# A Mamba scan with mixture-of-experts layer: a step's two sums in four 64x64 quarters of TensorE, small work placed anew

## The chip, the cores and the metric

The kernel runs on one core of a Trainium2 chip. The metric is the device time of one execution in microseconds, lower is better.

## The reference

A selective scan (Mamba) block with residual and layer norm, and then a mixture-of-experts layer with expert-choice routing, residual and layer norm. Input x is 8 x 2048 x 256 float32; the inner width is 512, 16 states per channel. Cut to what matters:

```python
proj = x @ W_in
u, z = jnp.split(proj, 2, axis=-1)
uc = silu(causal_depthwise_conv(u, conv_w, conv_b))
dt_r, Bm, Cm = jnp.split(uc @ W_x, [32, 48], axis=-1)
dt = softplus(dt_r @ W_dt + b_dt)
A = -exp(A_log)
# over the tokens t, with a state h of 512 x 16:
h = exp(dt_t * A) * h + (dt_t * uc_t) * Bm_t
y_t = sum over the 16 states n of h[:, n] * Cm_t[n]
y = (y + uc * D_param) * silu(z)
x = layernorm(x + y @ W_out)
# then: rms norm, router logits, each of 16 experts takes its 1024 best tokens,
# gelu MLP, weighted scatter-add, divide by the sum of gates, residual, layernorm
```

## The kernel before

The program has a scan phase (`mamba_phase`), the experts' phase and a last layer norm. The change touches only the scan phase. It works in 32 chunks of 512 tokens (four blocks q = 0 to 3 of 128 tokens), and each chunk in N = 16 steps, one per state n. The 512 channels are four tiles m = 0 to 3 of 128 partitions, so that a chunk's state is `h[128 channels, m, 512 tokens]`. In a step:

- POOL (`drive`, L939) multiplies dt*u by the row of B for state n into `h`.
- ACT (`decay`, L645) makes exp(dt * A) in `da_ps` for each m; two of these fit into PSUM.
- DVE (`scan`, L812) runs the recurrence along the tokens, once per m, in place in `h`, and `carry` (L818) keeps the last column.
- PE (`turn_h`, L430) transposes the finished `h` of the step before, block by block in the order TURN = (2, 0, 3, 1), into `hT_ps[tokens, channels]`: bank 0 for blocks 2 and 3, bank 1 for blocks 0 and 1. Each bank holds one block at a time, so block 3 waits until block 2 has been read.
- Blocks 0 and 1: DVE (`add_h`, L828) multiplies by C and adds to `yT`.
- Blocks 2 and 3: ACT (`scale_h`, L655) multiplies by C into `chT`, and PE (`sum_h`, L436) adds it to `sum_ps[tokens, block, channels]` in PSUM, as a product with the identity matrix: one matmul of 512 columns per block and step. `under` (L414) starts these sums of a chunk with uc * D, and ACT's `copy_sum` (L667) copies them to `yT` at the chunk's end.

Beside this regular work each engine has small work for the neighbouring chunks: on PE the input projection `u` (L359) and `z` (L375), the convolution (`conv`, L367, diagonal matrices), the projection `x` to B, C and dt (L384), its turning (`c`, `turn_c`, L393) and the dt product (`project_dt`, L399), the transposes of y (`turn_y`, L443), the output projection (`out`, L452), the router (`route`, L467); on ACT their copies out of PSUM, silu and softplus; on DVE the gating with silu(z) (`gate`, L834), the residual (`add_residual`, L840), the norm's statistics and the router's softmax (`logits`, L854).

Each engine's order is written out by hand, in program order. The regular work of a step is fixed, and the tables at the top of the file (PE_AT, ACT_AT, DVE_AT, POOL_AT) say after which part of which step each piece of small work comes: 5.3 is step 5, after its 0.3 mark. On PE a step was, with `others(at)` issuing what the table has there:

```python
turn_h(s, slot, 2)
turn_h(s, slot, 0)
others(n + 0.0)
turn_h(s, slot, 3)
sum_h(s, 2, n == 0)
others(n + 0.3)
sum_h(s, 3, n == 0)
turn_h(s, slot, 1)
others(n + 0.6)
```

All small work on PE shares the two banks of `f_ps`. Waits (`Signal.wait_ge`) stand in the program order of the engine, so that what is behind a waiting instruction waits too.

## Time and profile before

| | us |
|---|---|
| median of 3 runs | 5610.65 |
| lowest, highest | 5607.6, 5620.83 |
| the profiled execution | 5598.56 |
| its span, first to last instruction | 5596.8 |
| PE busy (share of the span) | 4967.8 (89%) |
| DVE busy | 3839.6 (69%) |
| POOL busy | 3592.8 (64%) |
| ACT busy | 3468.2 (62%) |

The mean granted TensorE clock was 0.915. Busy times are unions of the instructions' times; a float32 matmul leaves two records on PE, a transpose one, each with a weight load (PEld). PE's records overlap in the profile, since their ends are modelled: what tells PE's pace is the distance from start to start.

### The profile page before, as it was taken

Reading aid. Unit: us, or ns where it says so; the run is one execution under the profiler, and the core shown is the slowest. Engines: PE = TensorE matmul, PEld = TensorE weight load, DVE = VectorE, ACT = ScalarE, POOL = GpSimd, SP = SyncE. Lnnn points to the kernel's source line nnn. Section 1 sums busy time; section 2 is a strip of 40 time slices with the busy share of each in tenths; the row PEclk is TensorE's granted clock in tenths of the full one; section 3 lists DMA queues with packets and bytes.
Section 4 is the critical chain, followed back from the end, with each engine's and each line's share of the span. In section 5 each row is a group of like instructions: output and inputs, shape, how many; then the busy total and the mean of one; then the engine's idle time right before and its main releaser. Section 6 shows DMA issues by size and latency. Waiting matters only on the chain. (4 is left out here: it accounts for less than half of the span.)

```text
span 5596.8 us, 73711 instructions
## 1 busy us (share of the span) xinstructions
PE 4967.8 (89%) x22137; PEld 3181.5 (57%) x22137; DVE 3839.6 (69%) x5162; ACT 3468.2 (62%) x5546; POOL 3592.8 (64%) x1266
## 2 busy tenths in 40 slices
PE   6999999999999999999999999999239999999960
PEld 3555555555555555555555555555127777777740
DVE  2898889888888988888888988898551111111117
ACT  3788888888887888877778887788002222222224
POOL 3788888788877888877888877887003333323321
PEclk8999999999999999999999999999558889888885
DMA  1111122111221111221112211112012222222239
GB/s 56 51 58 58 53 69 65 59 56 53 62 74 52 56 59 58 66 62 58 50 58 62 68 56 59 51 57 66 24 42 56 47 60 58 61 52 53 55 85 299
DMA packets 186495, 355.80 MB, mean 64 GB/s; under 512 B 17028, under 2 KB 155844, under 8 KB 165236
## 3 DMA queue, kind: packets, MB, share of 16 engines
q1 hardware_dynamic: 144628, 299.66, 16.9%
q0 software_dynamic: 24576, 34.68, 4.1%
q10 hardware_dynamic: 16896, 16.78, 0.9%
q8 instruction: 176, 2.88, 0.2%
q14 instruction: 219, 1.79, 0.1%
HBM read 262.23 MB, written 88.84 MB: 63 GB/s over the span
## 5 line engine op out<-in xcount | busy, mean ns | idle before, releaser
L939 POOL TENSOR_TENSOR sb_h<-sb_dtu,sb_b_row 128x2048 f32<-128x2048 f32 x512 | 2318.4, 4542 | 546.9 <-PE hT_ps L430 541.9
L812 DVE TENSOR_TENSOR_SCAN sb_h<-da_ps,sb_state,sb_h 128x512 f32<-128x512 f32 x1536 | 1909.4, 1272 | 121.1 <-ACT da_ps L645 101.8
L645 ACT ACTIVATE da_ps<-sb_dt,sb_a_neg 128x512 f32<-128x512 f32 x2050 | 1391.7, 688 | 171.3 <-DVE sb_h L812 150.5
L430 PEld LDWEIGHTS hT_ps<-sb_ident,sb_h 128*128 128x128 f32 x8208 | 993.8, 143 | 809.9 <-issue 465.7
L430 PE MATMUL hT_ps<-sb_ident,sb_h 128*128 128x128 f32 x8208 | 1199.6, 279 | 119.2 <-ACT sb_chT L655 94.0
L436 PE MATMUL sum_ps<-sb_chT,sb_ident 128*128 128x512 f32 x2052 | 1124.3, 633 | 7.9 <-ACT sb_chT L655 7.4
L655 ACT ACTIVATE sb_chT<-hT_ps,sb_cT 128x512 f32<-128x512 f32 x1026 | 703.1, 685 | 377.9 <-PE hT_ps L430 372.8
L828 DVE SCALAR_TENSOR_TENSOR sb_yT<-hT_ps,sb_cT,sb_yT 128x512 f32<-128x512 f32 x1026 | 752.7, 734 | 123.9 <-PE hT_ps L430 119.8
L812 DVE TENSOR_TENSOR_SCAN sb_h<-da_ps,sb_h 128x512 f32<-128x512 f32 x512 | 607.5, 1212 | 171.4 <-POOL sb_h L939 101.9
L1435 POOL DMA_INDIRECT rows_acc<-sb_give,sb_idx x128 | 305.4, 2386 | 396.8 <-ACT sb_give L1339 320.1
L1425 POOL DMA_INDIRECT sb_rows<-rows_table,sb_idx x128 | 122.7, 958 | 661.7 <-DVE sb_idx L1380 475.6
L367 PE MATMUL f_ps<-sb_u,sb_conv_d 128*128 128x512 f32 x1088 | 536.0, 593 | 0.0
L436 PEld LDWEIGHTS sum_ps<-sb_chT,sb_ident 128*128 128x128 f32 x2052 | 337.5, 198 | 328.2 <-ACT sb_chT L655 223.5
L1292 PE MATMUL o_ps<-sb_w,sb_hT 128*128 128x256 f32 x2048 | 479.2, 399 | 0.0
L1339 ACT ACTIVATE sb_give<-sb_yb,sb_gates 128x256 f32<-128x256 f32 x128 | 58.1, 501 | 660.1 <-DVE sb_yb L1398 660.1
L1292 PEld LDWEIGHTS o_ps<-sb_w,sb_hT 128*128 128x128 f32 x2048 | 412.8, 202 | 62.1 <-issue 0.5
L1280 PE MATMUL h_ps<-sb_xeT,sb_w 128*128 128x512 f32 x1024 | 442.6, 593 | 0.2
L1378 DVE COPY sb_where_f<-list_ps 128x8 f32<-128x8 f32 x16 | 2.7, 167 | 578.8 <-PE list_ps L1255 578.8
L1329 ACT ACTIVATE sb_hT<-h_ps,sb_b 128x512 f32<-128x512 f32 x256 | 209.4, 818 | 263.7 <-PE h_ps L1280 263.7
L1398 DVE TENSOR_TENSOR sb_yb<-o_ps,sb_b 128x512 f32<-128x512 f32 x64 | 44.3, 692 | 467.6 <-PE o_ps L1292 467.6
L1280 PEld LDWEIGHTS h_ps<-sb_xeT,sb_w 128*128 128x128 f32 x1024 | 193.3, 190 | 238.6 <-issue 238.3
L1255 PEld LDWEIGHTS list_ps<-sb_where,sb_hot_lo 128*128 128x128 bf16 x2048 | 281.3, 306 | 22.7 <-DVE sb_where L1371 15.7
(154 smaller groups left out, 5756.3 us busy)
## 6 DMA issues: line engine op xcount, KB each, us to landing
sb_b_row<-b_rows SPq DMA_DIRECT2D x130, 1024.0 KB, 5.4
sb_w<-in_W SPq DMA_DIRECT2D x32, 1024.0 KB, 6.4
rows_table<-sb_row SPq DMA_DIRECT2D x33, 544.0 KB
sb_xT<-in_xT SPq DMA_DIRECT2D x34, 512.0 KB, 4.2
rows_acc<-sb_zeros SPq DMA_DIRECT2D x33, 514.0 KB, 7.3
sb_xk<-in_x SPq DMA_DIRECT2D x33, 512.0 KB, 4.0
rows_x<-sb_xk SPq DMA_DIRECT2D x33, 512.0 KB
sb_acc_f<-rows_acc SPq DMA_DIRECT2D x32, 514.0 KB, 6.1
```

The lines of the kernel that those rows point to most:

```text
L367: mm = pe.matmul(front("conv", m), conv_d[:, m, k, :], u[:, m, k:k + CH], start=k == 0, stop=k == TAPS - 1, skip_group_check=True)
L430: t = pe.transpose(hT_ps[:, 0 if q in ON_ACT else 1, m * P:(m + 1) * P], h[:, slot, m, q * P:(q + 1) * P], ident[:])
L436: pe.matmul(sum_ps[:, q - 2, :], ident[:], chT[:, q - 2, :], start=False, stop=last, skip_group_check=True).then_inc(summed.sem, 1)
L645: act.activation(da_ps[:, m % 2, :], dt[:, slot, m, :], ACT.Exp, scale=a_neg[:, m, n:n + 1]).then_inc(decayed.sem, 1)
L655: act.activation(chT[:, q - 2, :], hT_ps[:, 0, :], ACT.Copy, scale=cT[:, slot, q, n:n + 1]).then_inc(scaled.sem, 1)
L812: dve.tensor_tensor_scan(h[:, n % 4, m, :], da_ps[:, m % 2, :], h[:, n % 4, m, :], before, ALU.mult, ALU.add).then_inc(scanned.sem, 1)
L828: dve.scalar_tensor_tensor(yT[:, slot, q, :], hT_ps[:, 1, :], cT[:, slot, q, n:n + 1], yT[:, slot, q, :], ALU.mult, ALU.add).then_inc(adde ...
L939: pool.tensor_tensor(h[:, n % 4], dtu[:, slot], b_row[:, n // GN % 2, n % GN, :].unsqueeze(1).to_broadcast([P, M, CH]), ALU.mult).then_inc ...
L1255: mm = pe.matmul(list_ps, hot_lo[:].rearrange("p i b j -> p i (b j)")[:, :, ck], where[:].rearrange("p a i b j -> p (a i) (b j)")[:, :, ck ...
L1280: mm = pe.matmul(h_ps[:, n % 2, 0:HW], w1[:, par, k, f * P:(f + 1) * P], xeT[:, par, k, hf * HW:(hf + 1) * HW], start=k == 0, stop=k == KD ...
L1292: mm = pe.matmul(o_ps[:, n % 2, q % 2, :], hT[:, f, q * P:(q + 1) * P], w2[:, par, f, :], start=f == 0, stop=f == FT - 1)
L1435: pool.indirect_dma_start(out=d["acc"], out_offset=bass.IndirectOffsetOnAxis(ap=idx[:, par, q:q + 1], axis=0), in_=give[:, par, q, :], in_ ...
```

## The change

`sum_h` now does both blocks at once. It waits for both scaled copies and issues four matmuls, each on 64 rows and 64 columns of the array: tokens 0 to 63 of the blocks 2 and 3 go to the lower and upper half of bank 0 of `sum_ps`, tokens 64 to 127 of both to the halves of bank 1. So a bank of `sum_ps` holds the same token half of two blocks. `under` fills the banks in this order (eight matmuls with 64 columns of weights each instead of four with 128), and `turn_y` undoes it when it writes the transposes. `summed` counts one per step instead of two, and ACT's `scale_h` and `copy_sum` wait for the whole. The sum of block 2 no longer stands ahead of the 0.3 mark; the quarters stand behind it. The four tables are new. The diff, cut by renamed line positions only:

```diff
@@ -15,16 +15,16 @@
-PE_AT = dict(x=(0.0, 0.3, 0.6, 1.6), c=2.0, dt=(2.0, 2.0, 2.3, 3.6), under=(1.0, 1.3), y=(2.6, 3.0, 3.6, 3.6),
-             out=(4.6, 5.0, 5.6, 5.6), u=(6.0, 6.0, 6.0, 6.3, 6.6, 6.6, 6.6, 7.0), conv=(7.6, 7.6, 8.0, 8.3, 8.6,
-             9.0, 9.3, 9.6, 10.0, 10.0, 10.3, 10.6, 11.0, 11.3, 11.6, 11.6), xn=(12.0, 12.0), route=13.3,
-             logits=15.0, z=(12.6, 12.6, 12.6, 13.0, 13.6, 13.6, 13.6, 14.6), skip=(15.0, 15.0))
-ACT_AT = dict(sum=(0.3, 0.3), x=1.6, c=1.8, dt=(2.0, 2.6, 2.8, 3.6), exp=(2.6, 3.8, 4.3, 4.6), ln=5.6, halo=6.0,
-              u=(6.0, 6.3, 7.0, 7.6), conv=(8.3, 10.0, 11.6, 11.8), silu=13.6, x1=(6.6, 8.0, 9.0, 10.6), row=(7.8,
-              8.8, 9.0, 11.3), xn=(12.3, 12.6), z=(12.8, 13.0, 14.3, 14.8), skip=(15.0, 15.3), exps=14.3,
-              logits=15.6, probs=15.3)
-DVE_AT = dict(gate=(3.0, 3.6, 4.0, 4.0), add=(5.3, 5.6), norm=6.0, logits=13.3, probs=15.0)
-POOL_AT = dict(dt=(8, 9, 12, 12, 13, 15), root=8)
+PE_AT = dict(x=(0.0, 0.3, 0.3, 0.6), c=1.6, dt=(1.6, 2.0, 2.3, 3.0), under=(1.0, 1.3), y=(2.6, 3.0, 3.6, 4.3),
+             out=(4.3, 5.3, 5.6, 5.6), u=(6.0, 6.0, 6.0, 6.3, 6.6, 7.0, 7.0, 7.3), conv=(7.6, 8.0, 8.3, 8.6, 8.6,
+             9.0, 9.3, 9.6, 10.0, 10.3, 10.6, 10.6, 11.0, 11.0, 11.3, 11.6), xn=(12.0, 12.0), route=12.3,
+             logits=14.6, z=(12.6, 12.6, 13.0, 13.0, 13.3, 13.6, 14.0, 14.3), skip=(14.6, 14.6))
+ACT_AT = dict(sum=(0.6, 1.0), x=1.0, c=1.6, dt=(1.8, 2.3, 2.6, 3.3), exp=(3.0, 3.3, 4.6, 5.6), ln=5.8, halo=0.8,
+              u=(6.3, 6.6, 7.0, 7.6), conv=(9.6, 10.3, 11.3, 11.8), silu=12.6, x1=(6.8, 6.8, 7.3, 9.0), row=(7.6,
+              9.6, 10.6, 11.0), xn=(12.0, 12.3), z=(12.8, 13.3, 13.8, 14.6), skip=(14.6, 14.8), exps=13.8,
+              logits=15.8, probs=15.3)
+DVE_AT = dict(gate=(2.6, 3.3, 4.0, 4.0), add=(5.6, 6.0), norm=6.0, logits=12.6, probs=14.0)
+POOL_AT = dict(dt=(10, 10, 11, 12, 13, 15), root=8)
 class Count:
@@ -101,6 +101,7 @@
     TURN = (2, 0, 3, 1)
+    HP = P // 2
     ON_ACT, ON_DVE = (2, 3), (0, 1)
     uses = sorted((at, k, j, name) for k, name in enumerate(("x", "c", "dt", "u", "conv", "y", "out", "z", "skip", "xn",
@@ -185,6 +186,7 @@
         weights_in, set_up, a_ready = sem("weights_in"), sem("set_up"), sem("a_ready")
         zeroed, waited, pool_waited, sp_waited = sem("zeroed"), sem("waited"), sem("pool_waited"), sem("sp_waited")
+        pe_waited = sem("pe_waited")
         xT_in, xk_in, stored = signal("xT_in", 16), signal("xk_in", 16), signal("stored", 48, 1)
         b_stored, b_in = signal("b_stored", 16), signal("b_in", 16, 1)
@@ -200,7 +202,7 @@
         driven, decayed = signal("driven", 1, 1), signal("decayed", M)
         scanned, carried = signal("scanned", M, 1), signal("carried", 1, N)
         turned = signal("turned", Q, 4, 1)
-        added, scaled, summed = signal("added", 2, 2, 1), signal("scaled", 2, 2, 1), signal("summed", 2, 2, 1)
+        added, scaled, summed = signal("added", 2, 2, 1), signal("scaled", 2, 2, 1), signal("summed", 1, 2, 1)
         under_made, sum_copied = signal("under_made", 2), signal("sum_copied", 2)
         skipped, skip_copied = signal("skipped", 2), signal("skip_copied", 2)
@@ -410,9 +412,12 @@
             def under(c, slot, q):
                 sum_copied.wait_ge(pe, c, q - 2)
-                for m in range(M):
-                    mm = pe.matmul(sum_ps[:, q - 2, m * P:(m + 1) * P], uc[:, slot, m, q * P:(q + 1) * P], d_diag[:, m, :],
-                                   start=m == 0, stop=False, skip_group_check=True)
+                for block in range(2):
+                    at = (2 + block) * P + (q - 2) * HP
+                    for m in range(M):
+                        mm = pe.matmul(sum_ps[block * HP:(block + 1) * HP, q - 2, m * P:(m + 1) * P],
+                                       uc[:, slot, m, at:at + HP], d_diag[:, m, :],
+                                       start=m == 0, stop=False, skip_group_check=True)
                 mm.then_inc(under_made.sem, 1)
             def turn_h(s, slot, q):
@@ -431,16 +436,23 @@
                                      h[:, slot, m, q * P:(q + 1) * P], ident[:])
                 t.then_inc(turned.sem, 1)
-            def sum_h(s, q, last):
-                scaled.wait_ge(pe, s, q - 2)
-                pe.matmul(sum_ps[:, q - 2, :], ident[:], chT[:, q - 2, :], start=False, stop=last,
-                          skip_group_check=True).then_inc(summed.sem, 1)
+            def sum_h(s, last):
+                scaled.wait_ge(pe, s)
+                pe.sem_inc(pe_waited, 1)
+                for half in range(2):
+                    rows = slice(half * HP, (half + 1) * HP)
+                    for block in range(2):
+                        mm = pe.matmul(sum_ps[block * HP:(block + 1) * HP, half, :], ident[rows, rows], chT[rows, block, :],
+                                       start=False, stop=last, skip_group_check=True)
+                mm.then_inc(summed.sem, 1)
             def turn_y(c, slot, m):
                 out = bank("y", c, m, [(added, step(c, -1), None), (sum_copied, c, None)])
+                halves = out[:, 2 * P:].rearrange("p (a b i) -> p b a i", a=2, b=2)
                 for q in range(Q):
-                    t = pe.transpose(out[:, q * P:(q + 1) * P], yT[:, slot, q, m * P:(m + 1) * P], ident[:])
+                    t = pe.transpose(out[:, q * P:(q + 1) * P] if q in ON_DVE else halves[:, q - 2],
+                                     yT[:, slot, q, m * P:(m + 1) * P], ident[:])
                 t.then_inc(y_turned.sem, 1)
             def output(c, slot, j, half):
@@ -539,9 +551,8 @@
                     turn_h(s, slot, 0)
                     others(n + 0.0)
                     turn_h(s, slot, 3)
-                    sum_h(s, 2, n == 0)
                     others(n + 0.3)
-                    sum_h(s, 3, n == 0)
+                    sum_h(s, n == 0)
                     turn_h(s, slot, 1)
                     others(n + 0.6)
@@ -550,8 +561,7 @@
             s = step(final, -1)
             for q in TURN:
                 turn_h(s, 3, q)
-            for q in ON_ACT:
-                sum_h(s, q, True)
+            sum_h(s, True)
             for m in range(M):
                 turn_y(final, 1, m)
             for j in range(2):
@@ -651,7 +661,7 @@
                 if n == 0:
                     c_copied.wait_ge(act, c)
                 turned.wait_ge(act, s, TURN.index(q))
-                summed.wait_ge(act, s + -1, q - 2)
+                summed.wait_ge(act, s + -1)
                 act.activation(chT[:, q - 2, :], hT_ps[:, 0, :], ACT.Copy,
                                scale=cT[:, slot, q, n:n + 1]).then_inc(scaled.sem, 1)
@@ -662,7 +672,7 @@
             def copy_sum(c, slot, q):
-                summed.wait_ge(act, step(c, -1), q - 2)
+                summed.wait_ge(act, step(c, -1))
                 y_turned.wait_ge(act, c + -2)
                 act.activation(yT[:, slot, q, :], sum_ps[:, q - 2, :], ACT.Copy).then_inc(sum_copied.sem, 1)
```

How this moves instructions is shown at two places. `L52` and `ISA` rows are the waits and the counting for them. The first place is PE in step 1 of a chunk (the second of the sixteen), from its first transposes: `hT_ps<-sb_ident,sb_h` are transposes, `f_ps<-sb_uc,sb_w_x` the projection x, `sum_ps<-sb_d_diag,sb_uc` the product of `under`. Before:

```order
L430 MATMUL hT_ps<-sb_ident,sb_h 128x128 x8
L52 REGISTER_ALU
L414 MATMUL sum_ps<-sb_d_diag,sb_uc 128x128 x4
L52 REGISTER_ALU
L430 MATMUL hT_ps<-sb_ident,sb_h 128x128 x4
L436 MATMUL sum_ps<-sb_chT,sb_ident 128x512
L414 MATMUL sum_ps<-sb_d_diag,sb_uc 128x128 x4
L52 REGISTER_ALU
L436 MATMUL sum_ps<-sb_chT,sb_ident 128x512
L430 MATMUL hT_ps<-sb_ident,sb_h 128x128 x4
L384 MATMUL f_ps<-sb_uc,sb_w_x 128x512
```

Now:

```order
L435 MATMUL hT_ps<-sb_ident,sb_h 128x128 x8
L52 REGISTER_ALU
L418 MATMUL sum_ps<-sb_d_diag,sb_uc 64x128 x8
L52 REGISTER_ALU
L435 MATMUL hT_ps<-sb_ident,sb_h 128x128 x4
L418 MATMUL sum_ps<-sb_d_diag,sb_uc 64x128 x8
L52 REGISTER_ALU
L445 MATMUL sum_ps<-sb_chT,sb_ident 64x512 x4
L435 MATMUL hT_ps<-sb_ident,sb_h 128x128 x4
L52 REGISTER_ALU
L395 MATMUL f_ps<-sb_ident,sb_rest 128x16 x4
L401 MATMUL f_ps<-sb_rest,sb_w_dt 128x512
```

The sum of block 2 has gone from between the transposes of block 3 and the second `under`; the four quarters stand together behind it; and the last piece of x has given its place to the turning of C and a piece of dt, which before came in step 2.

The second place is DVE at the end of step 5 and the beginning of step 6: `sb_h<-da_ps,sb_h` are scans, `sb_yT<-hT_ps` the additions of blocks 0 and 1, `sb_xk<-f_ps` the output projection added to the residual. Before:

```order
L812 SCALAR_TENSOR_TENSOR sb_h<-da_ps,sb_h 128x512
L52 REGISTER_ALU
L840 TENSOR_TENSOR sb_xk<-f_ps,sb_xk 128x512
L812 SCALAR_TENSOR_TENSOR sb_h<-da_ps,sb_h 128x512
L52 REGISTER_ALU x2
L828 SCALAR_TENSOR_TENSOR sb_yT<-hT_ps,sb_cT,sb_yT 128x512
L818 TENSOR_REDUCE sb_state<-sb_h 128x4
L840 TENSOR_TENSOR sb_xk<-f_ps,sb_xk 128x512
L52 REGISTER_ALU x2
L812 SCALAR_TENSOR_TENSOR sb_h<-da_ps,sb_h 128x512 x2
L846 BN_STATS sb_stats<-sb_xk 128x6 x4
```

Now:

```order
L822 SCALAR_TENSOR_TENSOR sb_h<-da_ps,sb_h 128x512 x2
L52 REGISTER_ALU x2
L838 SCALAR_TENSOR_TENSOR sb_yT<-hT_ps,sb_cT,sb_yT 128x512
L828 TENSOR_REDUCE sb_state<-sb_h 128x4
L52 REGISTER_ALU
L850 TENSOR_TENSOR sb_xk<-f_ps,sb_xk 128x512
L52 REGISTER_ALU x2
L822 SCALAR_TENSOR_TENSOR sb_h<-da_ps,sb_h 128x512 x2
L850 TENSOR_TENSOR sb_xk<-f_ps,sb_xk 128x512
L856 BN_STATS sb_stats<-sb_xk 128x6 x4
```

Each of the two additions to the residual stands one or two scans later than before; the products that they take stand on PE where they stood, but for one piece that went from 4.6 to 4.3 and one from 5.0 to 5.3.

## Rows read from the trace of the kernel before

**Rows 1.** The page: busy us, share of the span, instructions.

```profile
PE 4967.8 (89%) x22137; PEld 3181.5 (57%) x22137; DVE 3839.6 (69%) x5162; ACT 3468.2 (62%) x5546; POOL 3592.8 (64%) x1266
```

**Rows 2.** Stretches (scan, rest): length, busy PE PEld DVE ACT POOL, PEclk, DMA share, GB/s.

```profile
118.20:3905.10 3786.90, 3611.17 (x16365) 2193.99 (x16365) 3335.90 (x4152) 3041.55 (x4881) 3102.68 (x959) 0.97 0.19 59
3905.10:5597.00 1691.90, 1278.89 (x5603) 953.72 (x5602) 491.95 (x981) 390.08 (x615) 463.41 (x296) 0.80 0.29 74
```

**Rows 3.** The same view, steps 0, 2, 5, 7, 11, 13, 14 of one chunk, its sum.

```profile
1542.14:1548.78 6.64, 6.64 (x23) 3.48 (x22) 6.07 (x7) 4.42 (x8) 1.57 (x2) 0.83 0.73 230
...
1554.90:1563.04 8.14, 7.91 (x40) 4.29 (x39) 6.25 (x9) 7.42 (x14) 4.52 (x2) 1.00 0.72 196
...
1577.26:1587.14 9.88, 9.88 (x54) 7.74 (x53) 7.23 (x11) 7.79 (x10) 7.23 (x2) 1.00 0.27 106
...
1594.84:1601.36 6.52, 6.52 (x28) 3.58 (x27) 6.05 (x10) 5.89 (x10) 6.52 (x2) 1.00 0.01 3
...
1621.22:1627.27 6.05, 6.05 (x28) 3.55 (x26) 5.95 (x10) 4.96 (x8) 6.05 (x2) 1.00 0.00 0
...
1633.59:1642.30 8.71, 8.71 (x45) 5.69 (x45) 6.50 (x11) 7.49 (x10) 8.71 (x3) 1.00 0.01 2
1642.30:1651.30 9.00, 6.68 (x30) 3.56 (x29) 5.95 (x9) 8.73 (x15) 8.77 (x3) 1.00 0.64 176
...
sum 115.89, PE 110.92 PEld 67.28 DVE 102.06 ACT 94.34 POOL 94.14; mean PE 6.93 PEld 4.20 DVE 6.38 ACT 5.90 POOL 5.88
```

**Rows 4.** Waits of DVE in the scan phase: us in total, times, longest.

```profile
DVE sb_h L812 <- ACT da_ps L645: 149.8, 121, 3.1
DVE sb_yT L828 <- PE hT_ps L430: 118.1, 166, 3.9
DVE sb_xk L840 <- PE f_ps L452: 78.7, 32, 2.6
DVE sb_lg_wide L854 <- PE f_ps L467: 52.3, 32, 1.7
```

**Rows 5.** PE in order of time: start, us from first start to last end.

```profile
1502.84 0.60 PE L430 MATMUL hT_ps<-sb_ident,sb_h 128*128 128x128 f32 x4
1503.28 1.02 PE L436 MATMUL sum_ps<-sb_chT,sb_ident 128*128 128x512 f32 x2
1504.14 1.02 PE L367 MATMUL f_ps<-sb_u,sb_conv_d 128*128 128x512 f32 x2
1505.00 1.02 PE L436 MATMUL sum_ps<-sb_chT,sb_ident 128*128 128x512 f32 x2
1505.85 0.60 PE L430 MATMUL hT_ps<-sb_ident,sb_h 128*128 128x128 f32 x4
```

**Rows 6.** PE in order of time, from the turning of C to dt.

```profile
1432.64 0.70 PE L393 MATMUL f_ps<-sb_ident,sb_rest 32*128 32x16 f32 x5
1433.08 0.69 PE L399 MATMUL f_ps<-sb_rest,sb_w_dt 32*128 32x512 f32 x1
1433.19 0.48 PE L393 MATMUL f_ps<-sb_ident,sb_rest 32*128 32x16 f32 x3
```

**Rows 7.** PE in step 2 of the chunk of rows 3, and a weight load.

```profile
1558.12 0.66 PE L430 MATMUL hT_ps<-sb_ident,sb_h 128*128 128x128 f32 x4
1558.62 1.02 PE L436 MATMUL sum_ps<-sb_chT,sb_ident 128*128 128x512 f32 x2
1559.57 1.12 PE L399 MATMUL f_ps<-sb_rest,sb_w_dt 32*128 32x512 f32 x2
1560.62 1.13 PE L436 MATMUL sum_ps<-sb_chT,sb_ident 128*128 128x512 f32 x2
...
1558.51 0.30 PEld L436 LDWEIGHTS sum_ps<-sb_chT,sb_ident 128*128 128x128 f32 x2
```

**Rows 8.** ACT and DVE in order of time, the step of rows 5.

```profile
1503.56 0.69 ACT L655 ACTIVATE sb_chT<-hT_ps,sb_cT 128x512 f32<-128x512 f32 x1 [0.29 <-PE hT_ps L430]
...
1506.64 0.73 DVE L828 SCALAR_TENSOR_TENSOR sb_yT<-hT_ps,sb_cT,sb_yT 128x512 f32<-128x512 f32 x1
```

## The prediction

> **What bounds the kernel now.** I read, in this order, the page's busy times, the busy time by stretches, the waits, and the instructions in order of time.
>
> The page says where the weight lies [rows 1]: PE (TensorE) is busy for 89% of the span, DVE (VectorE) for 69%. The busy time by stretches separates the scan phase [rows 2]: 3786.90 us of the 5596.8, with PE 3611.17, DVE 3335.90, POOL 3102.68 and ACT 3041.55. Everything after it (1691.90 us) is untouched by the change. There are 512 steps of the scan, in 32 chunks, so a chunk lasts 3786.90/32 = 118.3 us on average.
>
> One chunk step by step [rows 3] shows a DVE-bound pattern with bumps. A step in which DVE hardly waits takes 6.05 us (step 11). DVE sat idle for 115.89 - 102.06 = 13.8 us of this chunk, and above all in four steps: 2 (8.14 - 6.25 = 1.9 us), 5 (2.65), 13 (2.2) and 14 (3.05). In steps 5, 7, 11 and 13 PE's busy time is the whole step. So neither engine is the bound alone: PE is so full that work beside the regular rhythm makes DVE wait. The waits of DVE in the phase say the same [rows 4]: 118.1 us for transposed blocks, 78.7 for the output projection, 52.3 for the router's product, 249 us behind PE; 149.8 us behind ACT's decay factors.
>
> ACT causes most of the step-14 bump itself: it is busy 8.73 of the 9.00 us there [rows 3], with the two silus and their table loads. The change does not remove that.
>
> **What the quarters remove and add.** In a step before, the two sums are 4 PE records of 512 columns (a float32 matmul is two records). Records follow each other at 0.43 us: the first sum starts at 1503.28, the next work at 1504.14, the second sum at 1505.00, the next at 1505.85 [rows 5]. So 0.86 + 0.85 = 1.71 us.
>
> Now four matmuls of 64 rows by 64 columns, 8 records, each still streaming 512 columns. Three prices decide.
>
> First, overlap. No row has a 64x64 quarter. The nearest is where PE goes from L393 (rows 32 to 63 of the array) to L399 (rows 96 to 127): the L399 record starts at 1433.08, and three records of L393, earlier in the program, start at 1433.19 and after, inside its 0.69 us [rows 6]. So two pieces of the array that share no rows do run at once, and a later one even overtakes. I take it that this holds for all four quarters: the array time falls from four records to two, 2 x 0.43 = 0.86 us. Bounds: only quarters with different rows overlap, 4 x 0.43 = 1.72 us; none overlap, 3.44 us.
>
> Second, the weight loads. Eight must be issued before the last record can run. A 128-column load of a float32 matmul takes 0.11 us until the next may follow (x2 take 0.30 with 0.19 each) [rows 7], and the first load of the 32-row pair costs 0.10 (1.12 against 1.02), so I take it that the price goes by columns. With 64 columns I take half, 0.055; the bounds are 0.11, and 0 for loads fully hidden. At 0.055 the last quarter's first load is issued at 6 x 0.055 = 0.33, its record streams from 0.385, and with two records it ends at 0.385 + 0.86 = 1.24 us. At 0.11 it streams from 0.77 and ends at 1.63.
> The Trainium skill, "TensorE: Matmul & The Clock Gate", section "LDWEIGHTS (loading the stationary operand)", says that a load's time goes with its columns, not its rows; by its figure 64 columns would be an estimated 53 ns.
>
> Third, the change of the array's shape. From full-width to 32-row work PE pays twice [rows 7]: L399 starts at 1559.57, 0.52 us after the last L436 record (1559.05) instead of 0.43, and its pair takes 1.12 us instead of 1.02, since its first load is not hidden. The 0.09 is the change of shape; the load is counted above already. On the way back L436 starts 1.05 us after the pair's start (1560.62), of which the pair needs 0.53 + 0.43: 0.09 again; and a group of transposes behind such a restart takes 0.66 us instead of 0.60 [rows 7, 5]. Together 0.24 us per step.
>
> The sum is 1.24 + 0.24 = **1.48 us instead of 1.71**: 0.23 less per step, 16 x 0.23 = 3.7 us per chunk. Its bounds: 0.86 + 0.24 = 1.10 (0.61 less), and with slow loads 1.63 + 0.24 = 1.87 (0.16 more); without overlap it is a rival below.
>
> **The wait.** Before, the sum of block 2 lay between the transposes of block 3 and its scaled copy, and filled that time on PE: transposes at 1502.84, scaled by ACT from 1503.56 to 1504.25 [rows 5, 8]. Now all quarters wait for both copies. From the end of the transposes (0.44 us after their start) about 1.0 us must be filled by what stands at n+0.3. The table places at least one piece there (mostly 0.86 us) in fourteen of sixteen steps; steps 3 and 15 have none and are light for PE anyway. Behind the wait on PE stand the transposes of block 1, which DVE's second addition needs after its fourth scan. Before, they stood behind the same scaled copy and one sum of 0.86 us; now behind 1.48 us of quarters. I cost it at nothing: DVE takes those transposes at 1506.64, behind its scans, and PE could have them ready at 1504.25 + 1.48 + 0.60 = 1506.3 [rows 8]. If ACT's copy slips by more than 0.3 us, DVE waits; that cover is thin.
>
> **The product under the sums** (`under`) doubles from 16 to 32 records per chunk, of 128 columns in two shapes of 128x64. Before, eight records at a load's 0.11 [rows 7] were 0.87 us, twice. With overlap of the halves each is about 1.3, without it 1.73; and some 0.4 of shape changes: 1.3 to 2.1 us more per chunk, all in step 1, which also takes c and a dt piece (0.86 each) for its one x piece. Step 0 has four pieces of x instead of three (+0.86). PE's load over both, at 3.2 us of regular work a step, is near 15 us against DVE's 12.2, so the charge lies between 0 and 2.8 us. I take 1.0, since step 15 holds no small work on PE now and step 2 little.
>
> **The small work placed anew**, by the steps that have idle DVE time [rows 3]:
> - Step 2: the product x is ready a step earlier, c and the first dt move to 1.6; ACT's copy of c no longer stands before a scaled block. I take half of 1.9 us: 1.0.
> - Step 5: the second addition of the output moves from 5.6 to 6.0 on DVE, the first from 5.3 to 5.6, while the products stay. Their waits are 78.7/32 = 2.5 us a chunk [rows 4]; I take 1.4.
> - Steps 7 to 12 last 1633.59 - 1594.84 = 38.75 us together, against 6 x 6.05 = 36.3. Over steps 6 to 13 PE's load falls by one z piece that goes behind them, 0.86, and by 8 x 0.23: 2.7 us. I take 1.5, since DVE's own work caps the gain at 2.4 in steps 7 to 12.
> - Router: 12.3 and 12.6 instead of 13.3 and 13.3; of 52.3/32 = 1.6 us I take 0.4. Silu comes at 12.6 instead of 13.6: its 3 us move and stay.
>
> Sum per chunk: 1.0 - 1.0 - 1.4 - 1.5 - 0.4 = -3.3 us; times 32, **-106 us**. The profiled execution took 5598.56 us (span 5596.8), so 5493; the median of the runs is 12 us above it. Forecast **5505 us**. The unknown price of the quarters sets its own range: at 1.10 us PE gets 0.38 x 16 = 6.1 us a chunk more, of which perhaps a third shows (-65); at 1.87 it gets 6.2 less, of which half shows (+100). So 5440 to 5605.
>
> **Rivals.**
> 1. Quarters that share rows do not overlap, or work in program order. Then a step's quarters cost 1.72 + 0.11 + 0.24 = 2.07 us without column overlap. In strict order each quarter's first record starts only with the second of the one ahead: five records, 2.15 + 0.06 + 0.24 = 2.45. Over the forecast's 1.48 that is 9.4 or 15.5 us of PE per chunk. Between 9/16 of it (the steps 0, 1 and 6 to 12, that PE fills) and all of it shows: +170 to +300, or +280 to +495 us, hence 5675 to 5805, or 5785 to 6000. It decides from a price of about 1.9, where the half that shows eats the 106 us. For it: no row shows column pieces. Against it: the overtaking [rows 6]. Chance 15%. The same page of the Trainium skill ("Part 3: Packing small matmuls — row/col tiling") has matmuls strictly in program order in start and end, which would be the five-record case; here the L399 record that starts first contradicts it in the starts.
> 2. The gap between copy and sums is not filled, or PE's clock falls more. The granted clock was 0.83 in step 0 of the chunk shown and 1.00 after [rows 3]. Were another 10 us of each chunk at half clock (1.2 GHz for 2.4), PE would lose 5 us a chunk, +160 us: 5670. Chance 7%.
> 3. PE's relief is nothing beside ACT and DVE: the bumps only move. 5600 to 5620, 11%.
> 4. PE stops being the bound: of the 249 us behind PE nine tenths go: 5611 - 225 = 5385, 12%.
>
> The forecast has 55%. Faster: 55 + 12 = 67%; within 0.3% (17 us, about what a measurement here can tell): 10% of the third case; slower: 15 + 7 + 1 = 23%. The range 5400 to 5700 leaves out most of rival 4 and the dearer part of rival 1.
>
> **What would show it.** Right: L445's eight records in about 1.25 us, with starts of different quarters inside each other; 0.09 us on each side; DVE's waits for the output product under 40 us; a chunk of about 115 us; PE's busy time down by 100 us or more. Wrong: L445 records 0.43 us apart throughout; a new large wait of DVE's addition for the transposes; long waits of PE for chT with DVE idle behind them.

## The result, and the profile after

The changed kernel takes 5447.87 us (median of 4 runs, 5444.15 to 5453.0), against 5614.27 us for the kernel before in the same comparison: ratio 0.970, 95% interval 0.9685 to 0.9715. That is 166 us less. The forecast was 5505 us in a range of 5400 to 5700, and faster.

The page of the changed kernel, and below it the busy time by stretches of its scan phase and of all after it (columns as in rows 2), answer to [rows 1, 2]:

```profile
PE 4715.4 (87%) x24701; PEld 2928.3 (54%) x24701; DVE 3836.3 (70%) x5162; ACT 3436.3 (63%) x5546; POOL 3592.4 (66%) x1266
```

```profile
122.10:3754.40 3632.30, 3354.09 (x18929) 1939.05 (x18930) 3332.96 (x4154) 3013.85 (x4882) 3102.36 (x959) 0.98 0.20 62
3754.40:5448.00 1693.60, 1281.83 (x5604) 955.19 (x5603) 491.65 (x980) 385.87 (x614) 463.37 (x296) 0.80 0.29 74
```

In the profiled executions the scan phase is 154.6 us shorter (3786.90 to 3632.30), 4.8 us per chunk; the rest is the same within 2 us. (The whole differs there by 148 us and not by 166: the profiled execution of the kernel before took 5598.56 us, less than any other of it, with a granted clock of 0.915 where most others had 0.910 to 0.914.) PE's busy time in the phase fell by 257 us. DVE, ACT and POOL did the same work as before.

The quarters themselves, PE in order of time in step 9 of a chunk, and the weight loads of the same group:

```profile
1555.92 1.02 PE L369 MATMUL f_ps<-sb_u,sb_conv_d 128*128 128x512 f32 x2
1556.97 1.09 PE L445 MATMUL sum_ps<-sb_chT,sb_ident 64*64 64x512 f32 x8
1557.99 0.66 PE L435 MATMUL hT_ps<-sb_ident,sb_h 128*128 128x128 f32 x4
...
1556.94 0.24 PEld L445 LDWEIGHTS sum_ps<-sb_chT,sb_ident 64*64 64x64 f32 x8 [0.83 <-issue]
```

The same view, narrowed to the stretch of the first records of that group:

```profile
1556.97 0.66 PE L445 MATMUL sum_ps<-sb_chT,sb_ident 64*64 64x512 f32 x4
```

Four records of up to 0.64 us each fit into 0.66: four of the eight start within 0.02 us. The trace does not say which quarter a record belongs to. That these are one of each quarter is a reading, and e4 below, which has only two pieces of the array to use and starts two records at a time, supports it. The second four follow 0.45 to 0.5 us after the first record, and the next transposes start 1.02 us after it. The second convolution record starts at 1555.92 + 0.43 = 1556.35 and streams until 1556.78, so the quarters take 1557.99 - 1556.78 = 1.21 us here, and 0.06 more on the transposes behind: **1.27 us**, where the two sums cost 1.71.

Part of this is not the price of the quarters but a wait for ACT's second scaled copy, which ended at 1556.82:

```profile
1556.15 0.67 ACT L665 ACTIVATE sb_chT<-hT_ps,sb_cT 128x512 f32<-128x512 f32 x1
```

In step 5 of the same chunk that copy was ready 0.27 us earlier:

```profile
1526.79 1.89 PE L464 MATMUL f_ps<-sb_w_out,sb_sz 128*128 128x256 f32 x8
1528.61 1.09 PE L445 MATMUL sum_ps<-sb_chT,sb_ident 64*64 64x512 f32 x8
```

Eight records of 256 columns at 0.216 us stream until 1528.52, so the change of shape costs 0.09 us, and the quarters 0.09 + 1.02 + 0.06 = **1.17 us** when nothing is waited for. In 324 of the 512 steps the first record comes less than 0.2 us after the end of that copy, as in step 9.

DVE's waits in the phase answer to [rows 4]:

```profile
DVE sb_yT L838 <- PE hT_ps L435: 193.9, 132, 5.7
DVE sb_h L822 <- ACT da_ps L655: 58.8, 147, 1.3
```

The waits for the output product (78.7 us) and the router's (52.3) are gone from this list; that for the transposes grew from 118.1 to 193.9 us. The longest, 5.7 us, is in step 12 of a chunk. These are steps 0, 5 and 12 of one chunk and its sum, to be laid beside [rows 3]:

```profile
1489.98:1495.83 5.85, 5.62 (x27) 2.42 (x26) 5.85 (x8) 3.67 (x7) 5.16 (x2) 1.00 0.74 231
...
1525.79:1532.22 6.43, 6.36 (x38) 4.83 (x39) 6.43 (x10) 4.54 (x8) 5.61 (x2) 1.00 0.25 83
...
1572.38:1582.55 10.17, 7.96 (x50) 5.59 (x49) 6.38 (x11) 10.01 (x12) 10.17 (x4) 0.84 0.00 0
...
sum 113.05, PE 104.97 PEld 60.55 DVE 102.03 ACT 93.49 POOL 94.50; mean PE 6.56 PEld 3.78 DVE 6.38 ACT 5.84 POOL 5.91
```

Step 5 fell from 9.88 to 6.43 us; step 12 is the new long one, since the router's product and the silus, which stood in steps 13 and 14, meet there. Steps 12 to 14 together are as long as they were (24.65 us before and 24.66 now, means over all 32 chunks).

### The profile page after: what moved, and what is told of

It reads as the page before. It is cut to its first block and busy times, and to the rows that moved or that the text cites. A ratio compares the mean times of both kernels' runs of the same rounds, so it can differ in the third digit from the quotient of the medians.

```text
span 5448.4 us, 79296 instructions
## 1 busy us (share of the span) xinstructions
PE 4715.4 (87%) x24701; PEld 2928.3 (54%) x24701; DVE 3836.3 (70%) x5162; ACT 3436.3 (63%) x5546; POOL 3592.4 (66%) x1266
## 5 line engine op out<-in xcount | busy, mean ns | idle before, releaser
L655 ACT ACTIVATE da_ps<-sb_dt,sb_a_neg 128x512 f32<-128x512 f32 x2050 | 1411.5, 689 | 330.8 <-DVE sb_h L822 309.8
L435 PEld LDWEIGHTS hT_ps<-sb_ident,sb_h 128*128 128x128 f32 x8208 | 931.4, 142 | 971.8 <-issue 600.1
L435 PE MATMUL hT_ps<-sb_ident,sb_h 128*128 128x128 f32 x8208 | 1223.9, 282 | 100.6 <-ACT sb_chT L665 43.7
L445 PE MATMUL sum_ps<-sb_chT,sb_ident 64*64 64x512 f32 x4104 | 588.0, 642 | 67.2 <-ACT sb_chT L665 63.6
L445 PEld LDWEIGHTS sum_ps<-sb_chT,sb_ident 64*64 64x64 f32 x4104 | 117.6, 133 | 362.2 <-issue 361.2
L464 PE MATMUL f_ps<-sb_w_out,sb_sz 128*128 128x256 f32 x1056 | 250.9, 386 | 52.1 <-DVE sb_sz L844 52.1
```

The lines of the kernel that those rows point to most:

```text
L435: t = pe.transpose(hT_ps[:, 0 if q in ON_ACT else 1, m * P:(m + 1) * P], h[:, slot, m, q * P:(q + 1) * P], ident[:])
L445: mm = pe.matmul(sum_ps[block * HP:(block + 1) * HP, half, :], ident[rows, rows], chT[rows, block, :], start=False, stop=last, skip_group_ ...
L464: mm = pe.matmul(out[:, half * D:(half + 1) * D], sz[:, slot, m, q * P:(q + 1) * P], w_out[:, m, :], start=m == 0, stop=m == M - 1, skip_g ...
L655: act.activation(da_ps[:, m % 2, :], dt[:, slot, m, :], ACT.Exp, scale=a_neg[:, m, n:n + 1]).then_inc(decayed.sem, 1)
```

## The experiments

Twelve further kernels ran. The ratio is to the kernel before, beside which each ran. "Sums" says how often a step waits for the scaled copies, and how the sums are issued.

| | sums | tables | median us | ratio (95%) |
|---|---|---|---|---|
| before | two waits, full width | old | 5614 to 5619 | 1 |
| after | one wait, quarters | new | 5448 | 0.970 (0.9685 to 0.9715) |
| e1 | one wait, quarters | old | 5697 | 1.0145 (1.0129 to 1.0162) |
| e2 | two waits, full width | new | 5574 | 0.9923 (0.9907 to 0.9940) |
| e3 | one wait, full width | new | 5748 | 1.0224 (1.0207 to 1.0241) |
| e5 | one wait, full width | old | 5892 | 1.0489 (1.0471 to 1.0506) |
| e4 | one wait, column halves | new | 5901 | 1.0504 (1.0487 to 1.0522) |
| e6 | as e1, gaps filled | old | 5627 | 1.0021 (1.0008 to 1.0033) |
| e7 | as after, more PE work | new | 5805 | 1.0331 (1.0310 to 1.0352) |
| e8 | as after, sums behind the last transposes | new | 5497 | 0.9794 (0.9778 to 0.9811) |
| e9 | as after, `under` in turn | new | 5457 | 0.9721 (0.9708 to 0.9735) |
| e10 | as after, router later | changed | 5630 | 1.0024 (1.0012 to 1.0035) |
| e11 | as after, one gap filled | new | 5431 | 0.9677 (0.9665 to 0.9690) |
| e12 | e9 and e11, two gaps more | new | 5414 | 0.9635 (0.9622 to 0.9648) |

The busy time from the first scan to the end of the last is what the readings below use. Here are, in this order, before, after, e1, e2, e3, e5, e6, e9, e11 and e12; behind the length stand PE, PEld, DVE, ACT, POOL, and then the mean granted clock of TensorE:

```profile
118.20:3911.11 3792.91, 3616.84 (x16398) 2197.84 (x16398) 3341.84 (x4159) 3046.62 (x4893) 3102.68 (x959) 0.97 0.19 59
```

```profile
122.14:3759.85 3637.71, 3358.05 (x18958) 1941.51 (x18958) 3338.41 (x4159) 3019.09 (x4893) 3102.32 (x959) 0.98 0.20 62
```

```profile
118.38:4001.87 3883.49, 3462.18 (x18960) 2046.18 (x18960) 3361.95 (x4158) 3036.09 (x4893) 3102.11 (x959) 0.93 0.18 58
```

```profile
118.76:3885.99 3767.23, 3588.67 (x16396) 2194.96 (x16396) 3353.22 (x4159) 3022.46 (x4893) 3103.31 (x959) 0.98 0.19 59
```

```profile
119.95:4063.61 3943.66, 3659.59 (x16394) 2190.30 (x16395) 3359.59 (x4158) 3031.00 (x4893) 3105.97 (x959) 0.98 0.18 57
```

```profile
118.43:4207.81 4089.38, 3683.96 (x16396) 2217.37 (x16397) 3371.16 (x4158) 3039.99 (x4893) 3104.16 (x959) 0.96 0.17 55
```

```profile
118.01:3938.13 3820.12, 3587.98 (x19408) 2067.86 (x19408) 3357.11 (x4158) 3037.55 (x4893) 3102.93 (x959) 0.95 0.19 59
```

```profile
120.00:3764.87 3644.87, 3363.81 (x18958) 1936.45 (x18958) 3337.26 (x4159) 3016.24 (x4893) 3102.43 (x959) 0.97 0.20 62
```

```profile
119.94:3740.72 3620.78, 3386.93 (x19086) 1947.24 (x19086) 3338.84 (x4159) 3017.27 (x4893) 3102.23 (x959) 0.99 0.20 62
```

```profile
120.38:3720.57 3600.19, 3412.03 (x19214) 1937.21 (x19214) 3339.39 (x4159) 3015.79 (x4893) 3103.11 (x959) 0.99 0.20 62
```

In these traces the granted clock has two levels, half and full (1.2 and 2.4 GHz), so a mean of 0.97 means that 2 x 0.03 = 6% of the time was at the lower one. Length less PE's busy time is the time in which PE had nothing to do. The last column sums the stretches at 1.2 GHz in each trace's record of the clock, which is finer than the rounded mean (us, the same stretch):

| | scan phase | PE busy | PE idle | at 1.2 GHz |
|---|---|---|---|---|
| before | 3793 | 3617 | 176 | 228 |
| after | 3638 | 3358 | 280 | 163 |
| e1 | 3883 | 3462 | 421 | 525 |
| e2 | 3767 | 3589 | 179 | 147 |
| e3 | 3944 | 3660 | 284 | 157 |
| e5 | 4089 | 3684 | 405 | 289 |
| e6 | 3820 | 3588 | 232 | 348 |
| e9 | 3645 | 3364 | 281 | 242 |
| e11 | 3621 | 3387 | 234 | 106 |
| e12 | 3600 | 3412 | 188 | 106 |

Time at the lower level costs at most half of itself, by an estimate: a 512-column record of the sums lasts 0.59 us at the least in the kernel before, and 1.22 at the most, so PE's work there could have been done in half the time.

### Taking the change apart: e1, e2, e3 and e5

e1 is the changed kernel with the old tables, e2 the kernel before with the new ones. The edit of e1, cut to a part of two tables (all four go back; e2 has the reverse):

```diff
-PE_AT = dict(x=(0.0, 0.3, 0.3, 0.6), c=1.6, ...
+PE_AT = dict(x=(0.0, 0.3, 0.6, 1.6), c=2.0, ...
...
-ACT_AT = dict(sum=(0.6, 1.0), x=1.0, c=1.6, ...
+ACT_AT = dict(sum=(0.3, 0.3), x=1.6, c=1.8, ...
```

> The new sums in quarters, with the four tables of the kernel before. Theory A (the quarters make the gain, because PE gets about 0.46 us a step back): most of the 166 us, 100 us or more below the kernel before. Theory B (the new places of the small work make it): at most 50 us below, since the waits of DVE for the output product (79 us) and the router (52 us) stay. I expect 90 us below.

> The kernel before with the four new tables alone; the sums are two full-width matmuls, that of block 2 ahead of the 0.3 mark as before. Theory A: within 40 us of the kernel before. Theory B: 100 us or more below it. I expect 60 us below.

e3 and e5 keep the one wait but add in full width, with the new and the old tables. The edit of e3 against the changed kernel, cut to `sum_h`; `under` and `turn_y` also go back to the layout of before:

```diff
             def sum_h(s, last):
                 scaled.wait_ge(pe, s)
                 pe.sem_inc(pe_waited, 1)
-                for half in range(2):
-                    rows = slice(half * HP, (half + 1) * HP)
-                    for block in range(2):
-                        mm = pe.matmul(sum_ps[block * HP:(block + 1) * HP, half, :], ident[rows, rows], chT[rows, block, :],
-                                       start=False, stop=last, skip_group_check=True)
+                for block in range(2):
+                    mm = pe.matmul(sum_ps[:, block, :], ident[:], chT[:, block, :],
+                                   start=False, stop=last, skip_group_check=True)
                 mm.then_inc(summed.sem, 1)
```

> The changed kernel, but both sums are two full-width matmuls behind the one wait (layout, under and turn_y as before the change). It differs from the second run by the place of the sum of block 2 alone, and from the changed kernel by the quarters alone. If the array's time is what counts: about 0.46 us x 16 x 32 = 235 us of PE more than the changed kernel, of which half or more shows, so 110 to 230 us slower than it. If only the common wait helps, it is as fast as the changed kernel. Against the second run: 20 to 60 us slower if the gap between scaled copy and sums is badly filled, equal if it is filled.

> The four old tables, both sums as full-width matmuls behind the one wait. Against the kernel before it differs by the wait alone. With the new tables the wait cost 174 us and the quarters gave 300 back. If the old tables fill the time behind the transposes of block 3 worse (seven steps have nothing at the 0.3 mark, the new ones two), the wait costs more here: 5614 + 250 to 350, so 5870 to 5960. If the wait costs the same under both, 5790, and the quarters give only 90 us here.

Neither theory of e1 and e2 survives. The quarters with their one wait, in the old tables, made the kernel 79 us **slower** (5697 against 5618), the tables alone made it 44 us faster, and both together 166. The four corners and the two with the one wait show why. Going from two waits to one costs 5892.4 - 5616.7 = 276 us with the old tables, and 5748 - 5574 = 174 us with the new. The quarters give back 5892 - 5697 = 195 us with the old, and 5748 - 5448 = 300 with the new. So the new tables are worth 44 us with the old sums, and 249 us with the quarters.

The waits of PE over the whole scan phase in the two kernels with old tables, e5 and then e1, name the place:

```profile
PE sum_ps L440 <- ACT sb_chT L659: 239.9, 263, 7.5
```

```profile
PE sum_ps L445 <- ACT sb_chT L665: 231.1, 262, 7.5
```

Some 235 us of idle PE stand ahead of the sums, where the same list has 7.4 us for the kernel before and 63.4 for the changed one. Step 3 of e1 shows one of these waits: the old table has nothing at 3.3.

```profile
1603.91 0.66 PE L435 MATMUL hT_ps<-sb_ident,sb_h 128*128 128x128 f32 x4
1605.43 1.09 PE L445 MATMUL sum_ps<-sb_chT,sb_ident 64*64 64x512 f32 x8 [0.87 <-ACT sb_chT L665]
```

Seven steps of the old table have nothing there, two of the new.

That is not all of it. In e3 only 70.7 us of waits are listed ahead of the sums, and yet the one wait costs 174 us there. The rest is small and in most steps, behind a piece that does stand at the 0.3 mark, as in this step of e3 (PE, and then ACT's second scaled copy):

```profile
1704.99 1.02 PE L377 MATMUL f_ps<-sb_xT,sb_w_in 128*128 128x512 f32 x2
1706.03 1.96 PE L440 MATMUL sum_ps<-sb_chT,sb_ident 128*128 128x512 f32 x4
1707.82 0.60 PE L432 MATMUL hT_ps<-sb_ident,sb_h 128*128 128x128 f32 x4
...
1705.19 0.69 ACT L659 ACTIVATE sb_chT<-hT_ps,sb_cT 128x512 f32<-128x512 f32 x1 [1.21 <-PE hT_ps L432]
```

The piece streams until 1704.99 + 0.86 = 1705.85, the copy ends at 1705.88, and the sums start at 1706.03, 0.18 us late, though nothing changes its shape. They then take 1.79 us instead of 4 x 0.43 = 1.72. Where the copy was ready earlier, the sums of e3 start 0.43 us after the record before them, as without the wait, so the counting instruction that stands beside the wait in the diff (`sem_inc`) costs nothing by itself. In 392 of e3's 512 steps the sums start less than 0.2 us after the copy. The waits view misses these 0.18 us, since the modelled ends of the records before reach over them: they are in PE's busy time, which is 71 us more in e3 than in e2, beside 105 us more idle.

The table above also parts the 276 us of e5. Its profiled phase is 296 us longer than that of the kernel before: 229 us more idle PE, and 67 us more busy. The clock has a small part in it, 61 us more at the lower level, worth at most 31. In e2 it may have a large one: its 82 us less at the lower level are worth up to 41 of the 44 us gained. That the new tables gain anything else with the old sums is not shown.

### Which quarters overlap: e4

```diff
-                        mm = pe.matmul(sum_ps[block * HP:(block + 1) * HP, half, :], ident[rows, rows], chT[rows, block, :],
+                        mm = pe.matmul(sum_ps[block * HP:(block + 1) * HP, half, :], ident[:, rows], chT[:, block, :],
                                        start=False, stop=last, skip_group_check=True)
```

> The changed kernel, with the sums as four matmuls of 128 rows by 64 columns (rows of the identity that are zero take part), same result and places. Only two pieces can run at once. If column pieces overlap as row pieces do: four records' time, 1.72 + 0.17 + 0.15 = 2.0 us a step instead of about 1.25, 12 us of PE a chunk, so 150 to 350 us slower than the changed kernel. If column pieces do not overlap: 3.44 us and more, 700 us or more slower.

PE in order of time, in step 9 of a chunk, and the stretch of the first records alone:

```profile
1733.22 1.94 PE L445 MATMUL sum_ps<-sb_chT,sb_ident 128*64 128x512 f32 x8
1735.08 0.66 PE L435 MATMUL hT_ps<-sb_ident,sb_h 128*128 128x128 f32 x4
```

```profile
1733.22 0.65 PE L445 MATMUL sum_ps<-sb_chT,sb_ident 128*64 128x512 f32 x2
```

Column pieces overlap by pairs: the eight records take 1735.08 - 1733.22 = 1.86 us, four times 0.43 and a little, where the quarters take 1.02. So the overlap of the quarters is that of columns and of rows. The kernel is 5901 - 5448 = 453 us slower, above the 150 to 350 that I expected: the 0.84 us of a step times 512 are 430 us, and all of it shows.

### Is PE still the bound: e7

```diff
+            def fill():
+                pe.matmul(sum_ps[:, 0, :], zeros[:, 0:P], conv_d[:, 0].rearrange("p k i -> p (k i)"),
+                          start=False, stop=False, skip_group_check=True)
...
                     turn_h(s, slot, 1)
+                    if n >= 2:
+                        fill()
                     others(n + 0.6)
```

> The changed kernel with one useless full-width matmul (0.86 us) after the transposes of block 1 in steps 2 to 15: 12 us of PE work more a chunk, 385 us in all. If PE still bounds it: 230 us or more slower. If DVE and ACT bound it now: at most 120 us slower. I expect 200.

385 us of useless PE work made it 357 us slower: 93% of it shows. PE still bounds the changed kernel. For another 0.86 us on PE, a step gets 0.80 us longer.

### What the gaps cost beside their own time: e6, e11, e9 and e12

`fill` is that of e7. e6 is e1 with it ahead of the wait in the seven steps without work at the 0.3 mark; e11 is the changed kernel with two of them in step 12, ahead of the router's product:

```diff
                     others(n + 0.3)
+                    if n in (3, 4, 5, 7, 12, 14, 15):
+                        fill()
                     sum_h(s, n == 0)
```

```diff
                     turn_h(s, slot, 3)
+                    if n == 12:
+                        fill()
+                        fill()
                     others(n + 0.3)
```

> The first run (quarters, old tables) with one useless full-width matmul (zero weights, adds nothing) ahead of the wait in the seven steps that have nothing at the 0.3 mark. It adds 7 x 0.86 = 6 us of PE work a chunk, mostly where PE idled. Theory C (the first run is slow because PE idles long enough there for the granted clock to fall, 16.5 us a chunk at half clock against 6.8): half-clock time falls below 8 us a chunk and the time by 30 to 120 us, although work is added. Theory D (it is slow because of the wait itself): equal or slower by up to 60 us.

> The changed kernel with two useless full-width matmuls (zero weights, 1.72 us) in step 12, ahead of the router's product, where PE waits 2.2 us for ACT. If the idle time is what lets the granted clock fall in step 12 (4.1 us a chunk at half clock), that falls below 1.5 us a chunk and the time by 10 to 60 us, with the same program otherwise. If the many short matmuls of the router do it, or the fall costs nothing there: within 10 us.

e6 does 6 us more PE work per chunk than e1 and is 70 us faster. The granted clock went from 0.93 to 0.95 over the phase, from 525 us at the lower level to 348, which is 16.4 and 10.9 us a chunk. The time fell by what theory C gives; the time at the lower level fell, but not below the 8 us a chunk that it named. Steps 2, 3 and 4 of a chunk, first in e1, then in e6 (length, PE, PEld, DVE, ACT, POOL, clock):

```profile
1591.96:1602.51 10.55, 9.89 (x44) 5.08 (x42) 6.26 (x9) 9.04 (x16) 4.53 (x2) 0.68 0.56 152
1602.51:1609.55 7.04, 4.78 (x30) 2.54 (x29) 7.04 (x12) 4.61 (x8) 6.13 (x2) 0.98 0.00 0
1609.55:1617.43 7.88, 6.68 (x37) 5.32 (x38) 7.34 (x11) 5.68 (x10) 2.95 (x2) 0.79 0.01 2
```

```profile
1568.98:1578.41 9.43, 8.73 (x44) 4.78 (x43) 6.25 (x9) 8.63 (x16) 4.51 (x2) 0.82 0.63 171
1578.41:1585.45 7.04, 5.55 (x32) 2.73 (x30) 7.04 (x12) 5.19 (x9) 6.23 (x2) 0.98 0.00 0
1585.45:1593.32 7.87, 7.44 (x39) 5.50 (x40) 7.39 (x10) 5.59 (x10) 2.85 (x2) 0.80 0.01 2
```

Step 2 is 1.1 us shorter at 0.82 instead of 0.68. So theory C holds in its direction, and D is out: in e1 idle time ahead of the sums costs twice, once as a wait, and once as a lower clock. The fills ran while PE would have waited: of the 231 us of waits ahead of the sums e6 has 32.3, and PE's idle time fell by 189 us in all, for 193 us of fills. The 177 us less at the lower level are worth at most 88 us, enough for the gain. Idle time is not the only condition, though: e5 has as much of it ahead of its sums (240 us), with full-width sums, and only 289 us at the lower level. Why the clock falls so much further with the quarters is not shown.

In e11 the same was done where the changed kernel waits 2.2 us a chunk for ACT's copies of xn. It is 17 us faster than the changed kernel. The intervals overlap by a little (0.9665 to 0.9690 against 0.9685 to 0.9715), but all five runs, 5429 to 5432 us, lie below all four of the changed kernel, 5444 to 5453. The time at the lower level in step 12 fell from 4.1 to 2.1 us a chunk (means over the chunks), not below the 1.5 that I expected; over the phase it fell from 163 to 106 us. The gain is at the lower end of the expectation, and the condition that I had set was not met.

e9 lets the two 64-column halves of `under` take turns:

```diff
-                for block in range(2):
-                    at = (2 + block) * P + (q - 2) * HP
-                    for m in range(M):
+                for m in range(M):
+                    for block in range(2):
+                        at = (2 + block) * P + (q - 2) * HP
```

> The changed kernel with the eight matmuls of each under issued tile by tile, its two 64-column halves in turn, instead of first one half and then the other. In the changed kernel's trace sixteen records take 1.51 us, the first four and the last four of them one at a time. With halves in turn 16 records could take 8 x 0.11 = 0.9 us. 0.5 us less twice a chunk, in a stretch that PE fills: 10 to 30 us faster than the changed kernel. If the shape's second half still waits for the first: no change.

PE in order of time, the changed kernel and then e9:

```profile
1496.48 1.58 PE L418 MATMUL sum_ps<-sb_d_diag,sb_uc 128*64 128x128 f32 x16
```

```profile
1497.81 1.09 PE L418 MATMUL sum_ps<-sb_d_diag,sb_uc 128*64 128x128 f32 x16
```

The edit did what it should, 0.49 us less twice a chunk, and the kernel was not faster (5457, intervals of both overlap). Its clock is 0.97 instead of 0.98: 242 us of the phase at the lower level instead of 163, worth at most 39 us, where the edit saves 0.49 x 2 x 32 = 31 us of PE's time. e12 asks whether the clock took the gain, by adding the fills of e11 and one each in steps 4 and 15:

```diff
+                    for _ in range({4: 1, 12: 2, 15: 1}.get(n, 0)):
+                        fill()
```

> The two last edits together (under with its halves in turn; useless matmuls ahead of the router's product), and one useless matmul each in steps 4 and 15, where PE idles 2.2 and 2.0 us. With the halves in turn alone PE had 1 us less work a chunk and no gain, while its half-clock time went from 4.7 to 7.4 us a chunk. If the clock took that gain back: half-clock time below 4 us a chunk, and 15 us or more below the run with the filled gap alone (5431), so 5400 to 5416. If the shorter under is simply not on the path: 5425 to 5440.

5413.99 us, 17 us under e11, at the same time at the lower level (3.3 us a chunk, below the 4 that I had named). With the clock held, the shorter `under` and the two fills show; which of the two gave how much was not separated. e12 is the fastest here: 0.9635 of the kernel before, 34 us below the changed kernel.

### The long step 12: e8 and e10

e8 puts the transposes of block 1 ahead of the wait and the quarters:

```diff
-                    sum_h(s, n == 0)
                     turn_h(s, slot, 1)
+                    sum_h(s, n == 0)
```

> The changed kernel with the transposes of block 1 ahead of the quarters and their wait. These transposes need no scaled copy, and DVE waits 194 us for them in the changed kernel. If that wait is a real part of the path: 40 to 120 us faster than 5448, and that wait below 100 us. If it is only the place where a stall behind ACT's silu shows (the next scan waits for ACT anyway): within 20 us of 5448.

Neither theory holds: it is 49 us slower than the changed kernel. DVE's waits in the phase:

```profile
DVE sb_h L822 <- ACT da_ps L655: 187.8, 295, 2.6
...
DVE sb_yT L838 <- PE hT_ps L435: 101.3, 58, 3.4
```

The wait for the transposes fell from 194 to 101 us as it should, and DVE's wait for ACT's decay factors rose from 59 to 188. The mean clock over the phase was 0.96. The sums come later, and ACT's next scaled copy waits for them, with the decay behind it on ACT's queue; that this is the whole cause was not tested.

e10 moves the router's product out of step 12:

```diff
-... route=12.3, ... z=(12.6, 12.6, 13.0, 13.0, 13.3, 13.6, 14.0, 14.3)
+... route=13.0, ... z=(12.6, 12.6, 13.0, 13.0, 13.6, 13.6, 14.0, 14.3)
-DVE_AT = dict(... logits=12.6, ...)
+DVE_AT = dict(... logits=13.3, ...)
```

> The changed kernel with the router's product at 13.0 instead of 12.3 on PE (two pieces of z at 13.6) and its addition on DVE at 13.3 instead of 12.6. PE then does not wait 2.2 us for ACT's copies of xn ahead of the quarters of step 12. Theory E (that wait delays the transposes of block 1, so DVE): 40 to 80 us faster. Theory F (DVE waits for ACT's silu there anyway): within 20 us.

It is 182 us slower than the changed kernel, and neither theory saw it. PE, and then ACT, in order of time in step 13:

```profile
1644.66 1.88 PE L377 MATMUL f_ps<-sb_xT,sb_w_in 128*128 128x512 f32 x4
1649.78 3.59 PE L479 MATMUL f_ps<-sb_w_r,sb_xnT 128*128 128x16 f32 x16 [3.24 <-ACT sb_sz L609]
...
1645.32 1.89 ACT L613 ACTIVATE sb_sz<-sb_sz 128x2048 f32<-128x2048 f32 x1
1647.22 1.28 ACT L655 ACT_TABLE_LOAD   x1
1648.52 0.69 ACT L655 ACTIVATE da_ps<-sb_dt,sb_a_neg 128x512 f32<-128x512 f32 x1
1649.15 0.58 ACT L609 ACTIVATE sb_sz<-f_ps 128x512 f32<-128x512 f32 x1
```

Behind the first pieces of z, the product takes the bank of `f_ps` that one of them filled, and must wait for ACT's copy of it, which stands behind both silus and a table load. Everything behind it on PE waits too, the transposes of block 3 among it, and the clock is low there (0.69 over this step; the x16 group takes 3.59 us, and 1.96 in step 12 of the changed kernel). In the order of the changed kernel, the product comes before any z and finds its bank free. So the wait at 12.3 was left open by this run: it tried a worse one.

## Why the prediction was right

The direction and the main mechanism were right, and the size came out in the range of 5400 to 5700, at the lower end of the forecast's own, 5440 to 5605 (106 us forecast, 166 measured). But two of its steps were wrong and partly made up for each other, and that is luck: the wait cost 174 us where nothing was reckoned, and the quarters gave 300 us behind that wait. With the tables' 44 us that comes to 170. The signs of being right came: a chunk lasts 113.5 us on average (about 115 named), and PE's busy time fell by 257 us.

- **Overlap**: right. Four records start together in the changed kernel and two in e4, so the first rival, that pieces which share rows don't overlap, is out. So is its strict order, in which starts would lie 0.43 us apart and not 0.02. "TensorE: Matmul & The Clock Gate" of the Trainium skill (Part 3) has matmuls strictly in program order in start and end; in this trace four records start within 0.02 us, and if the two records of a matmul follow each other in the program, as they do in full width, that is not the order of the starts.
- **Price of the quarters**: 1.48 us forecast, 1.17 measured when the copy is ready. The change of shape was as read (0.09 on the way out, 0.66 for the transposes behind). The term of the loads was mis-sized: I put eight loads one behind the other at 0.055 us, and they took 0.24 us together, overlapping as the products do. The last record starts 0.50 us after the first, so loads and products take 0.93 us and not 1.24. In 324 steps the wait for the copy comes on top, 0.10 us in step 9 above.
- **The wait**: the step that failed. "I cost it at nothing" was wrong by a lot: one wait for two cost 174 us under the new tables (e3 against e2). I had the numbers for part of it: about 1.0 us to fill, and pieces of mostly 0.86. I reckoned only with DVE's need of the transposes, and not with what PE itself loses in each step (0.18 us in the step of e3 above). Of the signs of being wrong that I had named one came: DVE's wait for the transposes grew from 118 to 194 us. The clock has no part in these 174 us (147 us at the lower level in e2, 157 in e3).
- **How much of PE's time shows**: "perhaps a third" and "half" were too low. e7 has 93%. From e3 to the changed kernel a step's sums go from 1.79 to 1.02 us and the transposes behind lose 0.06, 0.71 x 512 = 364 us of PE's time, and 300 of them show.
- **`under`**: 1.3 us each forecast with overlap, 1.51 measured, since the halves overlap only in the middle. Steps 0 and 1 together grew by 0.8 us, where the forecast had 1.0.
- **The tables**: I took their terms one by one, from one chunk. The mean lengths of the steps over all 32 chunks, from the starts of their scans, can be laid beside the terms (they hold the effect of the sums as well):

| steps | before | after | change | forecast |
|---|---|---|---|---|
| 0 and 1 | 12.31 | 13.08 | +0.8 | +1.0 |
| 2 | 9.51 | 7.78 | -1.7 | -1.0 |
| 4 to 6 | 25.25 | 23.44 | -1.8 | -1.4 |
| 7 to 11 | 32.34 | 31.34 | -1.0 | -1.5, with step 12 |
| 12 to 14 | 24.65 | 24.66 | 0.0 | -0.4 |
| 3 and 15 | 14.46 | 13.39 | -1.1 | none |

The output product's wait went as named. Step 5 gave 3.3 us, and the steps beside it took 1.5 of them back. The router's gain did not come. The sum is -4.8 us a chunk against a forecast of -3.3. The largest surprise is step 2, and there the chunk of [rows 3] misled me: it had 8.14 us at a clock of 1.00, while over all chunks the step lasted 9.51 us, 3.17 of them at the lower level. After the change 0.43 us are left at that level, and at half of the difference that is up to 1.4 us of the 1.7. So part of the gain is the clock's, which the sum had left out: 228 us of the phase at the lower level before, 163 after, worth up to 32 us. What I did not see either is that the tables and the quarters need each other: without work at the 0.3 marks the wait costs 276 us, and the quarters give only 195 back.
- **The clock** (second rival): it did not happen in the changed kernel, but e1 shows what it would have been: 9.3 us more a chunk at the lower level than the kernel before.

The page's groups have the wait for the output product and the quarters' own row in the changed kernel. Over the whole program DVE waits 8.5 us for the output product, where it was 85.4 before:

```profile
L445 PE MATMUL sum_ps<-sb_chT,sb_ident 64*64 64x512 f32 x4104 | 588.0, 642 | 67.2 <-ACT sb_chT L665 63.6
L850 DVE TENSOR_TENSOR sb_xk<-f_ps,sb_xk 128x512 f32<-128x512 f32 x66 | 44.5, 674 | 8.5 <-PE f_ps L464 8.5
```
